# Value middle parts moved to another engine, one wait split by latent, W2 rows regrouped and the output stored by halves

## The diff under test

Four edits. The middle part of the values (a copy to bf16, four times 128x512) is made by ScalarE after the queries of the first group of heads, no longer by GpSimd. The expansion of the query latent waits for that latent's copy alone, and that of the key latent for its own. W2's rows are grouped as r * 128 + p in place of p * 8 + r, in the loads for the row maxima and in the loads for the products, so that output tile r holds 128 neighbouring features. The end of the kernel is rebuilt on that: b2 is loaded once, spread over all partitions, and GpSimd adds it to the residual, in place of ScalarE's addition to each output tile; the last two slices of the contraction are made tile by tile, so that a pair of output tiles is complete half way; and the output is stored as four transfers of half a row block (256 KB each), three issued by SyncE and the last by ScalarE, the first two when the first four output tiles are in.

```diff
@@ -75,8 +75,8 @@
     wo_t = Wo.rearrange("(k p) n -> p k n", p=P)
     w1_n = W1.rearrange("(n p) d -> n p d", p=P)
     w1_t = W1.rearrange("(c j p) n -> c p j n", j=CH, p=P)
-    w2_t = W2.rearrange("(p r) n -> p r n", r=KT)
-    w2_flat = W2.rearrange("(p r) n -> p (r n)", r=KT)
+    w2_t = W2.rearrange("(r p) n -> p r n", p=P)
+    w2_r = W2.rearrange("(r p) n -> r p n", p=P)
 
     top = ExitStack()
     with top:
...
             SBANKS = 4
             nb_chain, nb_ready = sem("nb_chain"), sem("nb_ready")
 
+            def w2_panel(r, c):
+                return w2_r[ds(r, 1), :, c * D:(c + 1) * D].rearrange("a p n -> p (a n)")
+
             def scores_sync(sp):
                 def load_panels(i, b, which):
                     c = i * 2 + b
-                    sources = (w2_flat[:, ds(c * (2 * D), D)], w2_flat[:, ds(c * (2 * D) + D, D)], w1_rows(c + IN_Q))
+                    sources = (w2_panel(i, 2 * b), w2_panel(i, 2 * b + 1), w1_rows(c + IN_Q))
                     for p in which:
                         q, buf, _ = scores_panels(i, b)[p]
                         load_panel(sp, q, buf, sources[p])
...
                                            (act_h[0][:, k, :], act_l[0][:, k, :]), k == 0, k == KT - 1)
                         last.then_inc(e_ready, 1)
                     pe.wait_ge(in_up, 48)
-                    pe.wait_ge(e_out, 2)
                     for u in range(KT // 2):
                         for i, c in enumerate((cq, ckv)):
                             n = 2 * u + i
                             pe.wait_ge(perm, i + 1)
+                            pe.wait_ge(e_out, i + 1)
                             if n >= 4:
...
+                    def value_mids():
+
+                        for kt in range(QT):
+                            for h in range(2):
+                                act.wait_ge(v_lo, 2 * kt + h + 1)
+                                act.activation(value_part(kt, h, 1), by_head(vrest[:, kt, h * HALF:(h + 1) * HALF]),
+                                               ACT.Copy).then_inc(val_mid, 1)
+
...
                         high_q(g + 2, 0)
                         high_p(g, 1)
                         high_q(g + 2, 1)
+                        if g == FIRST:
+                            value_mids()
                         if g == NG - 2:
...
                         for kt in range(QT):
                             for h in range(2):
                                 r = by_head(vrest[:, kt, h * HALF:(h + 1) * HALF])
-                                pool.wait_ge(v_lo, 2 * kt + h + 1)
-                                pool.tensor_copy(value_part(kt, h, 1), r).then_inc(val_mid, 1)
                                 pool.wait_ge(val_mid, 2 * kt + h + 1)
                                 pool.tensor_tensor(value_part(kt, h, 2), r, value_part(kt, h, 1), ALU.subtract).then_inc(val_ready, 1)
...
+            b2_rows = absh[:, 0, :, :].rearrange("p j q -> p (j q)")
...
                     for b in range(2):
                         sp.wait_ge(j_ready, i * (2 * KT) + KT * (b + 1))
                         load(sp, b, raw(b), w2_t[:, CH * b:CH * b + CH, ds(i * D + D, D)])
+                sp.wait_ge(r_max, NF + 1)
+                sp.dma_start(b2_rows, b2.rearrange("(o d) -> o d", o=1).to_broadcast([P, D])).then_inc(in_bias, 16)
                 for t in range(QT):
-                    sp.wait_ge(y_out, QT + t + 1)
-                    sp.dma_start(out_t[:, t, :], xr[:, t, :]).then_inc(out_done, 16)
-                sp.wait_ge(out_done, QT * 16)
+                    sp.wait_ge(y_out, t + 1)
+                    sp.dma_start(out_t[:, t, 0:HALF], xr[:, t, 0:HALF]).then_inc(out_done, 16)
+                sp.wait_ge(y_out, QT + 1)
+                sp.dma_start(out_t[:, 0, HALF:D], xr[:, 0, HALF:D]).then_inc(out_done, 16)
+                sp.wait_ge(out_done, 2 * QT * 16)
 
             def ffn2_tensor(pe):
                 pe.sem_inc(j_done, KT)
...
                 def turn(c1, b, k):
                     pe.wait_ge(j_rnd, c1 * KT + (k + 1))
                     turn_tile(b, k)
+
+                def output_product(b, nq, k, j, stop):
+                    r, n = CH * b + j, nq * KT + k
+                    return product(pe, bank[4 + r // 2][:, (r % 2) * T:(r % 2 + 1) * T],
+                                   (V_h[:, k, j * P:(j + 1) * P], V_l[:, k, j * P:(j + 1) * P]),
+                                   (hq_h[:, ds(n, 1), :].rearrange("p a q -> p (a q)"),
+                                    hq_l[:, ds(n, 1), :].rearrange("p a q -> p (a q)")), False, stop)
 
                 def step(c, b, nq, ahead, first=None):
                     for k in range(KT):
@@ -1874,26 +1895,29 @@
                             pe.wait_ge(b_lo, 4 + (NW1 + 1) * KT)
                         pe.wait_ge(j_lo, c * KT + (4 + k + 1))
                         pe.wait_ge(q2_lo, nq * KT + (k + 1))
-                        n = nq * KT + k
+                        if not ahead and k >= KT - 2:
+                            continue
                         for j in range(CH):
                             if first == 0 and k == 0 and j == 2:
                                 pe.wait_ge(q2_chain, 5)
                                 clear(5)
-                            r = CH * b + j
-                            last = product(pe, bank[4 + r // 2][:, (r % 2) * T:(r % 2 + 1) * T],
-                                           (V_h[:, k, j * P:(j + 1) * P], V_l[:, k, j * P:(j + 1) * P]),
-                                           (hq_h[:, ds(n, 1), :].rearrange("p a q -> p (a q)"),
-                                            hq_l[:, ds(n, 1), :].rearrange("p a q -> p (a q)")), False, not ahead and k == KT - 1)
-                            if not ahead and k == KT - 1 and j == 1:
-                                last.then_inc(y_acc, 1)
+                            last = output_product(b, nq, k, j, False)
                         last.then_inc(j_done, 1)
                         if not ahead and k == KT - 3:
                             rows_back(0)
 
+                def last_products(b, nq):
+
+                    for j in range(CH):
+                        for k in (KT - 2, KT - 1):
+                            last = output_product(b, nq, k, j, k == KT - 1)
+                        if j % 2:
+                            last.then_inc(j_done, 1)
+
                 def rows_back(h):
 
                     for r in range(CH * h, CH * h + CH):
-                        pe.wait_ge(y_bias, r + 1)
+                        pe.wait_ge(y_chain, r + 1)
                         for t in range(QT):
                             last = pe.transpose(bank[2 * t + h][:, (r % CH) * P:(r % CH + 1) * P],
                                                 yo[:, r, t * P:(t + 1) * P], ident[:, :])
...
                         step(i * 2 + b, b, i, True)
                 step(NCH - 2, 0, NQ - 1, True)
                 step(NCH - 1, 1, NQ - 1, False)
+                last_products(1, NQ - 1)
                 rows_back(1)
 
             def ffn2_scalar(act):
@@ -2002,9 +2027,8 @@
                         step(i * 2 + b, b, i + (USE_W2 + b), i, True)
                 step(NCH - 2, 0, USE_W2 + NQ - 1, None, False)
                 step(NCH - 1, 1, None, None, False)
-                for r in range(KT):
-                    act.wait_ge(y_chain, r + 1)
-                    act.activation(yo[:, r, :], yo[:, r, :], ACT.Identity, bias=b2c[:, r:r + 1]).then_inc(y_bias, 1)
+                act.wait_ge(y_out, QT + 2)
+                act.dma_start(out_t[:, 1, HALF:D], xr[:, 1, HALF:D]).then_inc(out_done, 16)
 
             def ffn2_gpsimd(pool):
                 pool.sem_inc(j_lo, 4 + KT)
@@ -2016,6 +2040,11 @@
                 with pool.Fori(1, NCH) as c:
                     for k in range(KT):
                         low(c, k)
+                pool.wait_ge(in_bias, 64)
+                for h in range(2):
+                    for t in range(QT):
+                        own = xr[:, t, COLS[h]]
+                        pool.tensor_tensor(own, own, b2_rows[:, COLS[h]], ALU.add).then_inc(b2_added, 1)
 
             def ffn2_vector(dve):
                 dve.sem_inc(j_rnd, 4 + KT)
...
 
                     dve.wait_ge(y_turned, h + 1)
                     for t in range(QT):
-                        v = xr[:, t, :].rearrange("q (p r) -> q p r", r=KT)[:, :, 4 * h:4 * h + 4]
-                        dve.tensor_tensor(v, bank[2 * t + h][:, :].rearrange("q (r p) -> q p r", p=P), v,
-                                          ALU.add).then_inc(y_out, 1)
+                        dve.wait_ge(b2_added, 2 * h + t + 1)
+                        v = xr[:, t, COLS[h]]
+                        dve.tensor_tensor(v, bank[2 * t + h][:, :], v, ALU.add).then_inc(y_out, 1)
 
                 dve.wait_ge(j_done, NCH * KT)
                 unscaled_outputs(range(CH))
                 add_rows(0)
-                dve.wait_ge(y_acc, 1)
-                unscaled_outputs((CH, CH + 1))
```

(17 more changed lines are left out.)

## What the kernel has to compute

```python
def reference(x, ctx_4096, ...):
    x = x + xattn(_layernorm(x), ctx_4096, Wq, bq, Wk, bk)      # softmax(Q K^T / 32) @ ctx
    x = x + attn(_layernorm(x), Wq_down, Wq_up, Wq_rope, Wkv_down, Wk_up, Wv_up, Wk_rope, Wo)
    x = x + ffn(_layernorm(x), W1, b1, W2, b2)
    return x

def attn(x, ...):            # 128 heads of 8 dimensions, 64 rotary dimensions, latent 128
    c_q, c_kv = x @ Wq_down, x @ Wkv_down
    q_c, k_c, v_c = c_q @ Wq_up, c_kv @ Wk_up, c_kv @ Wv_up
    q_r, k_r = x @ Wq_rope, x @ Wk_rope
    attn = softmax((q_c k_c^T + q_r k_r^T) / sqrt(72))
    return (attn @ v_c) @ Wo

def _linear8bit(x, W, b):    # used twice in ffn: W1 (4096 x 1024), then W2 (1024 x 4096)
    outlier = max over rows of |x| > 3.0
    return int8_rows(where(outlier, 0, x)) @ int8_rows(W).T + where(outlier, x, 0) @ W.T + b
```

## The kernel as it stood

| | before |
|---|---|
| time, median of 3 runs | 918.34 us (917.18 to 920.26) |
| profiled execution: time, span | 918.27 us, 916.4 us |
| TensorE busy (matmul) | 895.2 us, 98% of the span |
| TensorE busy (weight load) | 818.3 us, 89% |
| VectorE, ScalarE, GpSimd busy | 684.0, 626.9, 489.0 us |
| chain that ended last: TensorE, VectorE, ScalarE, GpSimd, DMA | 79%, 7%, 3%, 3%, 3% |

### One profiled run, no edit

The page is one execution under the profiler, slowest core; times in us unless marked ns, Lnnn a source line. Parts: engine busy times, 40 slices in busy tenths (PEclk is TensorE's granted clock), DMA queues, the critical chain, the costliest instruction groups (busy, mean ns, idle before and its releaser), DMA issues.

```text
span 916.4 us, 19071 instructions
## 1 busy us (share of the span) xinstructions
PE 895.2 (98%) x6877; PEld 818.3 (89%) x6877; DVE 684.0 (75%) x1090; ACT 626.9 (68%) x1093; POOL 489.0 (53%) x334
## 2 busy tenths in 40 slices
PE   8999999999999999999999999999899999999997
PEld 7998888888887889999999999987799999899997
DVE  6457766668546568888888888996988888887754
ACT  5424343565445578888888888886778787887862
POOL 0220000135343898677777877773177667376663
PEclk9999999999999999999999999999999999999999
DMA  8564776777754798665655656556233342224221
GB/s 321 208 254 184 298 263 235 281 269 306 276 193 127 211 280 281 187 207 175 197 170 184 209 177 199 167 198 191 93 139 129 147 160 115 93 93 183 92 93 47
DMA packets 80792, 174.83 MB, mean 191 GB/s; under 512 B 7728, under 2 KB 57680, under 8 KB 78160
## 3 DMA queue, kind: packets, MB, share of 16 engines
q1 hardware_dynamic: 80016, 173.63, 54.8%
q10 hardware_dynamic: 704, 0.23, 0.1%
HBM read 161.51 MB, written 11.53 MB: 189 GB/s over the span
## 4 chain that ended last, share of the span: by engine, by line
PE 79%; DVE 7%; ACT 3%; POOL 3%; DMA 3%; issue 2%; SPq 0%; DVEq 0%; ACTq 0%; POOLq 0%
PE bank L51 19%; PE bank L53 19%; PE bank L52 19%; PE bank L1456 4%; PE bank L1457 3%; PE bank L1427 3%; PE bank L579 3%; PE bank L1853 2%; PE bank L2140 2%; PE bank L1472 2%; DMA panel<-in_L_ffn_W_dram 1%; DMA ring<-in_L_xattn_Wq_dram 1%; POOL W_all L2381 1%; POOL wl L1038 1%; PE bank L337 1%
## 5 line engine op out<-in xcount | busy, mean ns | idle before, releaser
L1038 POOL TENSOR_TENSOR wl<-ring,wh 128x1024 fp32r<-128x1024 f32 x68 | 161.7, 2400 | 0.0
L51 PE MATMUL bank<-act_all,W_all 128*128 128x256 f32 (+1 forms) x512 | 153.6, 300 | 1.2 <-POOL W_all L2381 0.8
L51 PE MATMUL bank<-act_all,wh 128*128 128x256 f32 x512 | 144.6, 282 | 1.9 <-POOL wl L1038 1.4
L52 PE MATMUL bank<-act_all,wh 128*128 128x256 f32 x512 | 144.2, 282 | 0.0
L53 PE MATMUL bank<-act_all,wl 128*128 128x256 f32 x512 | 143.8, 281 | 0.0
L53 PE MATMUL bank<-act_all,W_all 128*128 128x256 f32 (+1 forms) x512 | 143.5, 280 | 0.0
L543 POOL TENSOR_TENSOR xa_WT_l<-ring,xa_WT_h 128x1024 fp32r<-128x1024 f32 x16 | 43.8, 2758 | 173.2 <-ACT xa_WT_h L538 163.3
L2381 POOL TENSOR_TENSOR W_all<-rnd,W_all 128x512 fp32r<-128x512 f32 x72 | 92.1, 1292 | 55.1 <-ACT W_all L2266 50.0
L1664 DVE TENSOR_TENSOR pl<-bank,ph 128x512 f16<-128x512 f32 x128 | 88.0, 687 | 44.8 <-ACT ph L1603 41.9
L1035 POOL CAST wh<-ring 128x1024 fp32r<-128x1024 f32 x68 | 68.8, 1040 | 68.1 <-PE bank L53 66.6
L51 PEld LDWEIGHTS bank<-act_all,wh 128*128 128x128 f32 x512 | 96.7, 189 | 3.0 <-POOL wl L1038 1.8
(11 more groups left out here) (279 smaller groups left out, 2573.5 us busy)
## 6 DMA issues: line engine op xcount, KB each, us to landing
ring<-in_ctx_dram SPq DMA_DIRECT2D x16, 2048.0 KB, 8.0
ring<-in_L_attn_Wq_rope_dram SPq DMA_DIRECT2D x32, 1024.0 KB, 6.3
ring<-in_L_ffn_W_dram SPq DMA_DIRECT2D x14, 2048.0 KB, 7.6
panel<-in_L_ffn_W_dram SPq DMA_DIRECT2D x48, 512.0 KB, 4.4
w1p<-in_L_ffn_W_dram SPq DMA_DIRECT2D x16, 512.0 KB, 3.7
ring<-in_L_xattn_Wq_dram SPq DMA_DIRECT2D x2, 2048.0 KB, 12.8
ring<-in_L_xattn_Wk_dram SPq DMA_DIRECT2D x2, 2048.0 KB, 7.8
ring<-in_L_attn_Wo_dram SPq DMA_DIRECT2D x4, 1024.0 KB, 4.9
```

The costliest lines, as they stand in the source:

```text
L51: pe.matmul(out, lh, rh, start=start, stop=False, skip_group_check=True)
L52: pe.matmul(out, lh, rl, start=False, stop=False, skip_group_check=True)
L1038: pool.tensor_tensor(half_of(l, i), half_of(r, i), f32(half_of(h, i)), ALU.subtract).then_inc(w_lo, 1)
```

## On the chip

Change in run time: -0.2%.

| | before | after |
|---|---|---|
| time, median of 22 runs each | 918.72 us (916.74 to 921.5) | 916.87 us (914.24 to 920.36) |
| ratio after to before | | 0.998, 95% interval 0.9971 to 0.9988 |
| profiled execution: time, span | 918.27, 916.4 us | 915.67, 913.8 us |

The change is faster by 0.2%, 1.85 us by the medians (918.72 - 916.87), where 3.9 us were forecast. The median lies just above the forecast range, which ended at 916.6 us.

What follows compares the result with a forecast made beforehand. TensorE, busy 98% of the span, was taken as the bound, so edits pay only where it stands still or after its last product. Heads 1.8 us plus end 2.1 us: 918.3 - 3.9 = 914.4 us, between 912.6 and 916.6.

Steps and rivals of the forecast that it cites:

- One wait split by latent: Around the heads: with its own wait the query latent's expansion starts at once, not after 0.52 us idle; about 0.45 us off.
- Middle parts of the values on ScalarE: Around the heads: four casts leave GpSimd for ScalarE's 3.24 us idle stretch; TensorE's 1.19 us wait vanishes; about 1.4 us.
- The end: After TensorE's last product: last additions start about 0.85 us earlier, last transfers take about 1.3 us less; together about 2.1 us.
- The new order of W2: W2's loads: rows still read in 4 KB pieces, landing well ahead of use; nothing counted.
- The way to the other side that was named: Regrouped W2 reads land later, hold up maxima and products by about 3 us, half the gains lost; about 919.5 us.

## Looking back

### Why the prediction was half right

The main cause of the outcome: the gains that were forecast for the heads and the end came for the most part, and reading W2's rows in the new order for the row maxima, to which the forecast gave no cost, took about half of them back. The changed kernel took 0.998 of the time before (1.85 us less). With only those reads put back in the old order it took 0.9959 of it (0.9943 to 0.9976), 3.8 us less; on the same chip, with those reads in the new order and only the products' reads put back, it took 917.29 us against 915.40. With all of W2 read in the old order the ratio was 0.9966 (0.9952 to 0.9979), 3.1 us less. The new order alone, put into the kernel before, cost 0.7 us (ratio 1.0008, 0.9999 to 1.0017). All these comparisons point the same way, but the size is not settled: 0.7 to 1.9 us. The forecast of 3.9 us was that of a kernel without this cost.

- **One wait split by latent: 0.45 us forecast.** Right, and a little low. TensorE's last product ahead of the expansion started at 298.58 us before and the expansion at 299.38, 0.80 us later; after, it started 0.12 us later (298.34 to 298.46): 0.7 us.
- **Middle parts of the values on ScalarE: about 1.4 us forecast.** Right. TensorE's wait of 1.19 us for GpSimd and the smaller one after it are gone, and the four copies fit ScalarE's idle time (2.19 us of 3.24). The two head edits alone gave a ratio of 0.998 (0.9969 to 0.9992), 1.8 us, as forecast for the pair, though the interval is wide (0.7 to 2.8 us).
- **The end: 2.1 us forecast, about 1.55 us in the trace.** The mechanism was right and the size off. The last additions start 0.64 us earlier against TensorE's last product, not 0.85. The forecast counted four scalings of output tiles behind that product, but before the first of them already started at 908.29, ahead of that product (908.69), so fewer were left to save. After, the scalings of the last pair take 0.88 us, and 0.53 us pass between them and the addition while TensorE turns the tiles. The stores end 0.9 us sooner, not 1.3: the two last transfers of 256 KB still follow each other, the second issued 0.60 us after the first (910.06 and 910.66 us). In the time the end is less sure: with W2 in the old order, adding it to the head edits took the median from 916.81 to 915.45 us, 1.4 us; with the new order and without the head edits the kernel took 919.05 us, ratio 1.0004 (0.9993 to 1.0016), no gain at all, and no run shows why.
- **The new order of W2: nothing counted.** This is the step that failed: a cost of 0.7 to 1.9 us stood at nothing. The argument was that the pieces stay at 4 KB and that the loads land ahead of their use. The pieces do stay, but their pitch in memory does not: a W2 row is 16 KB, so a panel for the maxima has its 128 pieces 128 KB apart in the old order and 16 KB in the new. Between 85 and 215 us the panels landed after 3.7 to 3.9 us (median) in the five traces in which they are read in the old order there, and after 4.1 to 4.5 us in the five of the new one; the context loads after 7.9 to 8.3 against 8.5 to 8.7 us. The two groups do not overlap (about a third of these panels are W1's, whose order is not changed). The loads for the products, four rows of a partition at once, landed after 7.4 to 7.6 us between 790 and 880 us in either order, and their order does not show in the time (ratio 0.9982 with it old, 0.998 with it new).
- The Trainium skill, page "DMA: Bandwidth & Descriptors", section "Latency and other measured facts", lists copies that slow down as the pitch of the rows grows, from 207 GB/s at 512 KiB to 103 GB/s at 4 MiB. It gives no pitch as small as here, and the traces show the opposite direction: the shorter pitch landed later.
- **The way to the other side that was named** was this very cost, late W2 reads that hold up the maxima and the products, put at 3 us with half of the gains lost. Of the two loads it named, that for the maxima cost time and that for the products did not, and the size was too large: 1.4 us (915.45 against 916.87 us, not taken side by side) and 1.9 us (915.40 against 917.29, on one chip) in the changed kernel.

What stays open is where and how that time is lost. The late landings and the loss go together, but no trace shows that the one causes the other. TensorE's stretch from the transposes of the first weights (near 24 us) to its last product ahead of the expansion (near 298 us), in which all 48 panels land, took 274.1 to 274.5 us in the four traces with all panels in the old order, and 274.3, 274.4, 274.6 and 275.5 us in the four with all in the new. Only the last, the new order alone, is clearly longer. The wait for a context load at 88 us is no answer: it was 0.9 us in the changed kernel, and 0.9 and 1.1 us in the two faster ones with all panels in the old order. Three of the four executions that were profiled with all panels in the new order lie 1.2 to 2.3 us under their kernel's median, so what slows the others may not be in the traces. With half of the panels in the old order, in either of the two stages of the cross attention, the ratios were 0.9971 and 0.9973; whether the stages share the cost is not decided. After 215 us, in the second stage, the landings of the two orders overlap (medians of 8.1 to 8.4 and 8.3 to 8.7 us).

The faster kernel with the panels put back is a measurement and not a kernel to keep: its maxima belong to other rows of W2 than those that they scale.

A first explanation fell: that the lead from the heads is spent at their end, where the last outputs go to DRAM and back. In the changed kernel's trace that trip to DRAM took 5.36 us against 4.62 before, but with the head edits alone it took 4.55 us and 2 us of lead were kept. In the seven traces with the head edits it took 4.55 to 5.36 us: the trip scatters.

### What to carry to other kernels

A load that keeps its pieces' size may still change its speed with their pitch in memory: when a layout is regrouped, time the loads that read it in each pattern, before and after. Where several edits sum to a fraction of a per cent, one trace is not a verdict: match the same instruction in both traces to see what an edit gives in its own stretch, and take the total from many runs.

### What the runs showed of the hardware that was not expected

Panels of 128 pieces of 4 KB land later with the pieces 16 KB apart than with 128 KB (medians of 4.1 to 4.5 against 3.7 to 3.9 us between 85 and 215 us, a third of the panels being W1's in either case), and 2 MB loads issued among them are drawn out too (8.5 to 8.7 against 7.9 to 8.3 us).

In two of ten traces one load of W1 in the feed-forward part came so late that ScalarE waited 2.3 and 2.5 us for it, where the kernel before waited 0.8 us and the changed one 1.0 us, and TensorE then waited 1.0 and 1.2 us. The kernels are not alike in what was edited, and no edit touches that load. Executions of one kernel spread over 1.5 to 6.1 us (914.24 to 920.36 for the changed one); how much of that comes from such late loads is not shown.
